# Two-source one-hot comparisons and a split last tile in a DLRM interaction tower

## What was changed

- The comparison that makes a one-hot row group on VectorE becomes a `scalar_tensor_tensor` that compares and then multiplies by a broadcast one, so it has two tensor inputs. ScalarE makes one or two of the eight row groups, in turn. The low part of a table is made in four quarters, interleaved with the comparisons.
- `xt` holds all four tiles (512 samples x 32 slots: vectors 0 to 5 twice, then the rest), and looked-up vectors are copied straight into it; `found` and the copies out of it are gone. The tables have five buffers instead of eight.
- Layer 1 has five steps instead of six. `zt` holds all four tiles; the dense features go into its unused rows, loaded once. VectorE zeroes `zt` at the start.
- Products of tiles 0 and 1 come before the layers of tile 0, and products of tile 2 before the layers of tile 1. The copies of `gram` follow the whole tile's products, no longer each half.
- The last tile is in two parts: the vectors of its first three blocks give products, copies and three layer-1 steps; the rest give late products in two halves and two steps.
- Layer 2 computes samples x 256 with the bias as a one-row product, and layer 3 is one VectorE operation that applies the relu, multiplies by `w3` and accumulates.

```diff
+BUFFERS = 5
+BY_ACT = [2, 1, 2, 1, 2, 1, 2, 1]
+BY_DVE = [ROWS_EACH - n for n in BY_ACT]
+SQUARES = [sum(BY_ACT[:k]) for k in range(K + 1)]
...
+STEPS, EARLY = 5, 3
+LATE = STEPS - EARLY
+EARLY_COLS = VECS - GROUP * STEPS
+LATE_COLS = EARLY_COLS + GROUP * EARLY
+LOWS = [(3, 1), (2, 1 + EARLY)]
+def height(q, early):
+    return DUPS + (EARLY_COLS + EARLY * (q + 1) - 1 if early else LATE_COLS + LATE * (q + 1) - 1)
+SPARES = [(0, height(0, True), 17, 3), (1, height(1, True), 14, 3), (2, height(2, True), 11, 3), (3, height(3, True), 1, 2)]
+BLOCKS = [[9, 10], [11, 12, 13, 14], [15, 16, 17, 18], [19, 20, 21, 22], [23, 24, 25, 26]]
+NB = len(BLOCKS)
+TP = 3
+FIRST = ([("lookup", 0), ("lookup", 1), ("block", 0), ("block", 1), ("lookup", 2), ("block", 2), ("lookup", 3),
+          ("block", 3), ("lookup", 4), ("block", 4)] + [("lookup", k) for k in range(5, K)])
+BEFORE = 2
+LAST = TILES - 1
+EARLY_BLOCKS = 3
+EARLY_ROWS = height(GROUP - 1, True)
...
-        xt = sb("xt", [D, P, QUAD])
-        zt = sb("zt", [P, STEPS, P])
+        xs = sb("xs", [D, B])
+        xt = sb("xt", [D, B, SLOTS])
+        zt = sb("zt", [P, STEPS, TILES, P])
...
+        def z_copies(eng, copy, t, samples, main_done, done):
+            eng.wait_ge(s_gram, t + 1)
+            z_early(copy, t, samples).then_inc(main_done, 1)
+            if t < LAST:
+                z_late(copy, t, samples, 0, GROUPS)
+            eng.wait_ge(main_done, t + 1)
+            z_lows(copy, t, samples).then_inc(done, 1)
+        def z_rest(eng, copy, samples, done):
+            for f in range(2):
+                eng.wait_ge(s_gram, TILES + f + 1)
+                z_late(copy, LAST, samples, GROUPS // 2 * f, GROUPS // 2 * (f + 1)).then_inc(done, 1)
...
+            def last_one_hots(k):
                 act.wait_ge(s_ids[k], 16)
-                act.activation(off[:, k % 2, :], ids_all[:, k, :], ACT.Square,
-                               bias=last_row[:, :]).then_inc(s_off, 1)
-                act.wait_ge(s_off, k + 1)
+                if k >= 1:
+                    act.wait_ge(s_last, k)
                 if k >= 2:
                     act.wait_ge(s_look, k - 1)
-                act.activation(hot[:, k % 2, BY_DVE, :], off[:, k % 2, :], ACT.Relu,
-                               bias=1.0, scale=-1.0).then_inc(s_last, 1)
-            picked_id_loads(act, 0)
+                for n, c in enumerate(range(BY_DVE[k], ROWS_EACH)):
+                    act.activation(off[:, n, :], ids_all[:, k, :], ACT.Square, bias=neg_row[:, c:c + 1]).then_inc(s_off, 1)
+                for n, c in enumerate(range(BY_DVE[k], ROWS_EACH)):
+                    act.wait_ge(s_off, SQUARES[k] + n + 1)
+                    made = act.activation(hot[:, k % 2, c, :], off[:, n, :], ACT.Relu, bias=1.0, scale=-1.0)
+                made.then_inc(s_last, 1)
+            def found(k):
+                act.wait_ge(s_look, k + 1)
+                v = k + 1
+                if v < DUPS:
+                    copy(xt[:, :, v], lookup_bank(k))
+                copy(xt[:, :, DUPS + v], lookup_bank(k)).then_inc(s_found, 1)
...
+            xt_block(act, copy, 1, 0)
+            xt_block(act, copy, 1, 2)
+            z_copies(act, copy, 0, (0, 1), s_main_a, s_za)
+            xt_block(act, copy, 1, 4)
+            z_copies(act, copy, 1, (0, 1), s_main_a, s_za)
+            xt_block(act, copy, 2, 0)
+            relus(0)
+            xt_block(act, copy, 2, 2)
+            xt_block(act, copy, 2, 4)
+            z_copies(act, copy, 2, (0, 1), s_main_a, s_za)
+            relus(1)
+            xt_block(act, copy, 3, 0)
+            relus(2)
+            xt_block(act, copy, 3, 2)
+            z_copies(act, copy, LAST, (0, 1), s_main_a, s_za)
+            xt_block(act, copy, LAST, 4)
+            z_rest(act, copy, (0, 1), s_za)
+            relus(LAST)
...
-                for c in range(BY_DVE):
-                    made = dve.tensor_scalar(hot[:, k % 2, c, :], ids_all[:, k, :],
-                                             row_no[:, c:c + 1], None, ALU.is_equal)
-                    if c in (HALF - 1, BY_DVE - 1):
+                n = 0
+                for c in range(BY_DVE[k]):
+                    made = dve.scalar_tensor_tensor(hot[:, k % 2, c, :], ids_all[:, k, :], row_no[:, c:c + 1],
+                                                    ones[:, 0:1].to_broadcast([P, B]), ALU.is_equal, ALU.mult)
+                    if c in (HALF - 1, BY_DVE[k] - 1):
                         made.then_inc(s_hot, 1)
...
+                    if c >= HALF:
+                        low_quarter(k, n)
+                        n += 1
+                while n < QUARTERS:
+                    low_quarter(k, n)
...
+            def results(t):
+                dve.wait_ge(s_l2, t + 1)
+                dve.scalar_tensor_tensor(h2[:, :], ps2[:, :], 0.0, w3_sb[:, :], ALU.max, ALU.mult,
+                                         accum_out=y_sb[:, t:t + 1]).then_inc(s_y, 1)
...
+            xt_block(dve, dve.tensor_copy, 1, 1)
+            z_copies(dve, dve.tensor_copy, 0, (2, 3), s_main_v, s_zv)
+            xt_block(dve, dve.tensor_copy, 1, 3)
+            z_copies(dve, dve.tensor_copy, 1, (2, 3), s_main_v, s_zv)
+            xt_block(dve, dve.tensor_copy, 2, 1)
+            results(0)
+            xt_block(dve, dve.tensor_copy, 2, 3)
+            z_copies(dve, dve.tensor_copy, 2, (2, 3), s_main_v, s_zv)
+            results(1)
+            xt_block(dve, dve.tensor_copy, 3, 1)
+            results(2)
+            z_copies(dve, dve.tensor_copy, LAST, (2, 3), s_main_v, s_zv)
+            xt_block(dve, dve.tensor_copy, LAST, 3)
+            z_rest(dve, dve.tensor_copy, (2, 3), s_zv)
+            results(LAST)
...
-            def products(f):
-                for g in range(FILL):
...
+            def products(t, groups, rows_used, vectors):
+                v0, v1 = vectors
+                for g in groups:
                     for s in range(GROUP):
-                        b = (f * FILL + g) * GROUP + s
-                        last = pe.matmul(
-                            gram[QUAD * s:QUAD * s + LOW_ROWS, f, g * COLS:(g + 1) * COLS],
-                            xt[:, b, 0:LOW_ROWS], xt[:, b, 1:VECS], start=True, stop=True,
-                            tile_position=(0, QUAD * s))
+                        b = P * t + QUAD * s + g
+                        last = pe.matmul(gram[QUAD * s:QUAD * s + rows_used, g, v0 - 1:v1 - 1],
+                                         xt[:, b, 0:rows_used],
+                                         xt[:, b, DUPS + v0:DUPS + v1], start=True, stop=True,
+                                         tile_position=(0, QUAD * s))
                 last.then_inc(s_gram, 1)
...
+            def all_products(t):
+                blocks_in_xt(t, range(NB))
+                if t >= 1:
+                    z_done(t)
+                products(t, range(GROUPS), QUAD, (1, VECS))
+            def layers(t, steps):
+                layer1(t, 0, steps)
+                layer1(t, 1, steps)
+                for c in range(2, C1):
+                    layer2(t, c - 2)
+                    layer1(t, c, steps)
                 layer2(t, C1 - 2)
                 layer2(t, C1 - 1)
...
+            every = range(STEPS)
+            for k in range(3):
+                transposes(1, k)
+            all_products(0)
+            transposes(1, 3)
+            transposes(1, 4)
+            all_products(1)
+            pe.wait_ge(s_ones, 1)
+            pe.wait_ge(s_spare, 16 * len(SPARES))
             pe.wait_ge(s_w1, 16 * STEPS)
             pe.wait_ge(s_w2, 16)
             pe.wait_ge(s_small, 48)
-            for t in range(TILES - 1):
-                layers(t, (transposes(t + 1, k, True) for k in range(NB)))
-                open_products(t + 1)
-                layer3(t)
-            layers(TILES - 1, ())
-            layer3(TILES - 1)
-def pair_rows():
+            transposes(2, 0)
+            transposes(2, 1)
+            layers(0, every)
+            for k in range(2, NB):
+                transposes(2, k)
+            all_products(2)
+            layers(1, every)
+            transposes(3, 0)
+            transposes(3, 1)
+            z_done(LAST)
+            layers(2, every)
+            transposes(3, 2)
+            blocks_in_xt(LAST, range(EARLY_BLOCKS))
+            products(LAST, range(GROUPS), EARLY_ROWS, (1, LATE_COLS))
+            transposes(LAST, 3)
+            z_done(TILES)
+            for c in range(C1):
+                layer1(LAST, c, range(EARLY))
+            transposes(LAST, 4)
+            blocks_in_xt(LAST, range(EARLY_BLOCKS, NB))
+            for f in range(2):
+                products(LAST, range(GROUPS // 2 * f, GROUPS // 2 * (f + 1)), QUAD, (LATE_COLS, VECS))
+            z_done(TILES + 2)
+            layers(LAST, range(EARLY, STEPS))
```

(72 more changed lines are left out.)

347 lines of the change are left out of this document (138 added, 209 removed).

## The computation

```python
def reference(r_dense_x, ids, tbl_0, ..., tbl_25, W_top1, b_top1, W_top2, b_top2, W_top3):
    # 512 samples, 26 fields, D = 128; r_dense_x [512, 128], ids [512, 26]
    # tbl_f: 1000 rows (8 fields), 1250 (9), 12500 (8) or 125000 (1), each row of 128 fp32
    e = jnp.stack([tbl_0[ids[:, 0]], ..., tbl_25[ids[:, 25]]], axis=1)      # [512, 26, 128]
    combined = jnp.concatenate([e, r_dense_x[:, None, :]], axis=1)          # [512, 27, 128]
    interact = jnp.einsum('bfd,bgd->bfg', combined, combined)
    z = interact[:, _TRIU_I, _TRIU_J]                                       # 351 pairs
    h = jnp.concatenate([z, r_dense_x], axis=1)                             # [512, 479]
    h = jnp.maximum(h @ W_top1 + b_top1, 0.0)                               # [512, 512]
    h = jnp.maximum(h @ W_top2 + b_top2, 0.0)                               # [512, 256]
    return h @ W_top3                                                       # [512, 1]
```

## Baseline

| | |
|---|---|
| time, median of 3 runs | 134.54 us (132.73 to 135.37) |
| time of the profiled execution | 133.75 us |
| its span in the trace | 131.9 us |
| TensorE matmul, busy | 102.8 us (78%) |
| VectorE, busy | 65.7 us (50%) |
| ScalarE, busy | 71.6 us (54%) |
| GpSimd, busy | 80.7 us (61%) |
| granted TensorE clock, mean | 0.871 of full |
| chain that ended last | POOL 53%, PE 18%, issue 15%, DMA 7%, DVE 4% |

### Its profile

How to read it: one execution, slowest core, us unless ns; L and a number is a source line. 1 busy time by engine, 2 the same in 40 slices (tenths; PEclk the granted TensorE clock), 3 DMA queues, 4 the chain that set the end, 5 groups by cost and what they waited for, 6 DMA issues and landing times.

```text
span 131.9 us, 3645 instructions
## 1 busy us (share of the span) xinstructions
PE 102.8 (78%) x1516; PEld 89.5 (68%) x1516; DVE 65.7 (50%) x160; ACT 71.6 (54%) x163; POOL 80.7 (61%) x80
## 2 busy tenths in 40 slices
PE   4989999204999997349998858999655999447991
PEld 4857777104788886339996738997545999447981
DVE  1499999970039910895030796021599011791000
ACT  3495669820138793899121799213599323792222
POOL 2498898887788887777778778778777720000000
PEclk9999999955589999997799985699995599955999
DMA  3999999982121102212213212113122110000000
GB/s 67 315 409 396 384 388 288 356 295 62 46 60 42 40 22 63 60 46 60 67 40 84 58 48 60 47 52 79 52 60 63 41 40 6 21 5 0 5 0 1
DMA packets 7539, 13.94 MB, mean 106 GB/s; under 512 B 2364, under 2 KB 3428, under 8 KB 7524
## 3 DMA queue, kind: packets, MB, share of 16 engines
q1 hardware_dynamic: 5076, 8.73, 19.4%
q0 software_dynamic: 2304, 4.72, 13.3%
q10 hardware_dynamic: 144, 0.26, 0.8%
HBM read 13.71 MB, written 0.00 MB: 104 GB/s over the span
## 4 chain that ended last, share of the span: by engine, by line
POOL 53%; PE 18%; issue 15%; DMA 7%; DVE 4%; POOLq 1%; ACT 1%; DVEq 0%
POOL rows L248 53%; PE hid L425 11%; DMA rows<-tbl,idx 4%; DVE zt L185 3%; PE ps L434 3%; DMA idx<-ids 3%; PE tp L408 2%; PE gram L416 1%; POOLq L71 1%; DVE zt L177 1%; ACT h L322 0%; PE ps L443 0%; DVEq L71 0%; ACT y_sb L256 0%; POOLq L245 0%
## 5 line engine op out<-in xcount | busy, mean ns | idle before, releaser
L248 POOL DMA_INDIRECT rows<-tbl,idx x72 | 79.8, 1108 | 24.8 <-issue 21.3
L425 PE MATMUL hid<-zt,w_sb 128*128 128x128 f32 x192 | 30.6, 328 | 5.2 <-DVE zt L185 5.2
L395 PE MATMUL hid<-hot,part 128*128 128x512 f32 x128 | 33.5, 420 | 0.8 <-ACT part L256 0.8
L425 PEld LDWEIGHTS hid<-zt,w_sb 128*128 128x128 f32 x192 | 29.5, 242 | 5.9 <-issue 5.9
L395 PEld LDWEIGHTS hid<-hot,part 128*128 128x128 f32 x128 | 24.9, 201 | 7.8 <-ACT part L256 1.1
L256 ACT ACTIVATE zt<-gram 26x96 f32<-26x96 f32 (+1 forms) x80 | 24.5, 307 | 10.2 <-PE gram L416 9.2
L349 DVE TENSOR_SCALAR hot<-ids_all,row_no 128x512 fp32r<-128x512 int32 x56 | 22.9, 480 | 13.9 <-PE hid L395 9.7
L416 PE MATMUL gram<-xt 128*29 128x26 f32 x1024 | 15.8, 194 | 7.6 <-issue 5.8
L185 DVE COPY zt<-gram 26x96 f32<-26x96 f32 x64 | 21.0, 328 | 1.0
L408 PE MATMUL tp<-ident,rows 128*128 128x128 f32 x72 | 12.1, 301 | 11.0 <-DMA rows<-tbl,idx 10.9
L416 PEld LDWEIGHTS gram<-xt 128*29 128x29 f32 x1024 | 12.7, 107 | 11.0 <-issue 9.9
(11 more groups left out here) (19 smaller groups left out, 29.2 us busy)
## 6 DMA issues: line engine op xcount, KB each, us to landing
tbl<-picked_tables SPq DMA_DIRECT2D x8, 512.0 KB, 8.1
ids_all<-picked_ids SPq DMA_DIRECT2D x7, 256.0 KB, 8.1
w_sb<-w SPq DMA_DIRECT2D x6, 256.0 KB, 7.6
rows<-tbl,idx POOLq DMA_INDIRECT x72, 2.5
w_sb<-w SPq DMA_DIRECT2D x1, 512.0 KB, 11.0
ids_all<-picked_ids ACTq DMA_DIRECT2D x1, 256.0 KB, 4.4
found<-x_t SPq DMA_DIRECT2D x1, 256.0 KB, 14.3
zt<-x_t SPq DMA_DIRECT2D x12, 18.0 KB
```

Of the source, the lines that this page charges most:

```text
L248: pool.indirect_dma_start(rows[:, t % 2, p - AHEAD, :], None, tables[f][:, :], bass.IndirectOffsetOnAxis(ap=idx[:, t, f:f + 1], axis=0),). ...
L395: last = pe.matmul(lookup_bank(k), part[:, i, n, c, :], hot[:, i, c, :], start=n == 0 and c == 0, stop=n == PARTS - 1 and c == ROWS_EACH - 1)
L425: last = pe.matmul(chunk(c), w1_sb[:, j, c * P:(c + 1) * P], zt[:, j, :], start=j == 0, stop=j == STEPS - 1)
```

## A guess before measuring

Gathers were taken to bound the middle of the kernel before; after lookups near 52 us, TensorE and copies set the pace: layers 2 until 101, early part until 112, then 13 us, span about 125, time 127.0 us, range 119 to 136.

## Timing with the edit

The kernel now needs 8.5% more time.

The kernel after takes 145.55 us (median of 4 runs, 144.38 to 147.3) against 134.33 us for the kernel before, measured with it: a ratio of 1.085, 95% interval 1.068 to 1.102. The medians in this document are of all runs of a kernel; where a ratio is given, it leaves out the runs with a disturbance, which is why a ratio and two medians can differ by a per cent.

The account below looks back on a forecast made before the run.

Parts of the forecast that it names:

- its price of the last tile in two parts: End of the kernel: early products, copies and early steps until 112 us, then 13 us for the rest.
- The last gather ends near 96, two chances in three: Middle: if the two-source comparison stops the slowing, 26 gathers save 0.4 us each; chance two in three.
- the hoped-for 10 us: Gathers in the lookup stage: 26 at 0.4 us less each, about 10 us in all.
- I take 600 ns for the comparison, 5.2 us per table, the lookups end near 52 us: Lookup stage: VectorE needs 5.2 us per table, TensorE 4.2; eight tables end near 52 us, as now.
- the 9.7 us in which the old order was said to wait for a transposed block: Lookup stage of the kernel before: 9.7 us lost, so the dearer comparison still ends near 52 us.
- Products take 3.2 us a tile: TensorE after the lookups: each tile's products cost 3.2 us.
- Layers 2 until 101 us: TensorE before the last tile's early products: layers of tile 2 run from 93 us and end at 101.
- Early products, copies and early steps until 112, then 13 us: Last tile: first part until 112 us, then last block, late products, copies, two steps, layer 2 and output, 13 us.
- if gathers stay slow the tail behind them is cut to about 17 us: End of the kernel: slow gathers end at 106 us, a tail of about 17 us follows, nearly the same time.
- Five steps instead of six save: Layer 1: 4 of 24 products saved per tile, 0.25 us each.
- products ahead of the layers: Tiles 0 to 2: products 1 at 62 us, layers 0 by 77, products 2 until 83, layers 1 until 93.
- The strongest way to the other side: Lookups end at 60 us with gathers still slow, unoverlapped copies add 3 us per tile: 138 us; slower had chance 0.14.

## Looking back

### Why the prediction was wrong

The prediction was 127 us, range 119 to 136; 145.55 us was measured. **The main cause of the loss is the last tile in two parts, and the second is the comparison's own price.** With the last tile whole, and nothing else changed, the kernel takes 138.48 us, 7.1 less; with the one-source comparison back it takes 141.46 us, 4.1 less; with both 134.34 us, which is the kernel before to 1%. Either part alone was enough to keep it slower. The steps of the prediction that failed are its price of the last tile in two parts (24 us from the end of tile 2's layers, 32.1 measured) and its times up to there (101 us, 110.9 measured); together they are the 18 us between its span of 125 and the measured 143.0.

- **"The last gather ends near 96, two chances in three": wrong.** Before, the last gather ended at 106.2 us, after at 104.6. The slow gathers were put down to the comparison alone. The trace after shows that beside two-source comparisons a gather takes 1.02 us instead of 1.25, but that one which a subtraction holds takes 1.35 to 2.37 us. All gathers together were busy for 79.8 us before and 78.0 after; undisturbed, 72 of 0.945 us would be 68.0, so the hoped-for 10 us were most of all there was to gain. With the one-source comparison back in the new kernel the last gather started at 98.5 us, 5.2 us earlier and not later. Gathers that had ended at 96 would not have let the last tile start earlier: TensorE was not through with tile 2 before 110.9.
- **"I take 600 ns for the comparison, 5.2 us per table, the lookups end near 52 us": under-sized.** A comparison took 745 ns, and they started 0.66 us apart. The subtraction in quarters took four pieces 0.34 us apart, 1.4 together, where it took 1.2 whole. (That TensorE needs 4.2 us per table is right, 33.5 us for eight, but 16 x 0.42 is 6.7: the matmuls overlap. And the 9.7 us in which the old order was said to wait for a transposed block are VectorE's; TensorE waited 7.5 us for gathered rows there.) The last lookup ended at 55.7 us, after 50.1 before. The direction was seen, the size was not. With the old comparison the last lookup matmul started at 50.6 us instead of 55.3.
- **"Products take 3.2 us a tile": wrong by 2 us each time.** The figure came from a row of 164 matmuls and their 2.05 us. The gap of 1.8 us before the next 92, which stands in the next row of the same trace, was left out. A tile's products took 4.9 to 6.7 us before, and 5.1 to 5.4 for each of the first three tiles after. There are five sets of them after instead of four.
- **"Layers 2 until 101 us": 110.9.** The products of tile 1, taken at 62 us, started at 69.8, so 7.8 of the 9.9 us had gone by then: 3.7 in the lookups, 2.2 in the products of tile 0, and 1.9 in transposes and waits before and behind them. Most of the rest came with the products of tile 2 (7.5 us for the 6 allowed).
- **"Early products, copies and early steps until 112, then 13 us", and "if gathers stay slow the tail behind them is cut to about 17 us": wrong, and the largest single term.** The 11 and 13 us were 13.6 (110.9 to 124.5) and 18.5 (124.5 to 143.0). The tail behind the last gather was 38.4 us (104.6 to 143.0), after 25.7 before. The 17 us were worked out as if TensorE stood ready when the last rows land. It was still busy with tile 2, so the split had nothing to hide, and its second products, transposed block, copies and waits were plain additional work. The prediction's own sum says as much: its gathers end at 96 us and its layers of tile 2 at 101.
- **Where TensorE is on time, the split costs more still, and a part of that is the clock, which the sum left out.** With the split put into a kernel in which TensorE is ready (with the one-source comparison back and the waits named below mended, tile 2 was done at 101.3 us and the last rows landed at about 101.7), it costs 10.8 us (135.78 against 124.97). In a pair of traces 11.5 us apart this is 7.7 us of work and waits, and about 4 us because the last layers then run at a granted clock of 0.50, that is 1.2 GHz, where they have 1.00 without it. The clock was still full in the second products, in which TensorE was in use for 2.5 of 4.5 us; it then waited 1.8 us and had the lower clock for the 8.7 us behind, though it was busy in 8.6 of them. The Trainium skill, "TensorE: Matmul & The Clock Gate", "Part 1: The HAM clock gate", says that the array's clock is at half after an idle stretch; the trace agrees so far, with 1.22 us for a pair of layer-2 matmuls behind that wait against 0.69.
- **"Five steps instead of six save", "products ahead of the layers": right, but given back.** With both costly parts undone, putting the layers first again costs 9.6 us (143.9 against 134.34; 7.3 by the fastest runs). What gave it back was, first, a later start of the first products, 54.6 us against 50.6 before, with both costly parts undone. ScalarE had more to do there: each looked-up vector is copied into xt at 1.16 us where the copy into `found` took 0.60, and five of them twice, and it makes twelve row groups instead of eight. With one row group per table again, the time fell by 1.8 us, a gain of about 1% that is hardly clear of the noise. Second, the copies of z behind a whole tile's products, rightly foreseen as no longer overlapped, made TensorE wait 5.3 us twice. With ScalarE at one row group, the last looked-up vector copied for tile 0 first, tile 1's transposes between the last lookups, two relus between the copies of z and the early layer-1 steps ahead of the late copies, the kernel takes 124.97 us, 0.946 of the kernel before, which is what the prediction had hoped for from the change as it stood. Whether some of these edits would have helped the kernel before as much was not tried.
- **The strongest way to the other side, lookups until 60 us and unoverlapped copies, 138 us:** it named both rightly, put the lookups 4 us too late (55.7) and missed the split. That 138 us is what the kernel with a whole last tile took (138.48) is chance: there the lookups ended near 54.

The Trainium skill, "SBUF — State Buffer", section "Who interferes with whom", says that GpSimd and VectorE share a second pair of ports as an exclusive lock, and that a VectorE instruction in a two-port mode contends for it, as does one with two SBUF inputs against a GpSimd instruction that reads SBUF. The traces agree that VectorE holds gathers back, and that such a gather ends 0.8 us after the subtraction it met (23.82 against 23.02 us). They do not agree that every instruction with two SBUF inputs holds it alike: the two-source comparison, whose second input is one broadcast column, let gathers through in 1.02 us, and with the one-source comparison a gather of 1.09 us lay beside three subtraction pieces. That the subtraction plays a part could be read in the trace of the kernel before, where this gather ended 0.9 us behind it:

```profile
15.86 1.22 DVE L357 TENSOR_TENSOR part<-tbl,part 128x1024 fp32r<-128x1024 f32 x1
15.96 2.02 POOL L248 DMA_INDIRECT rows<-tbl,idx  x1 [0.30 <-issue]
```

What stays open is why the gathers of the new kernel are faster with the one-source comparison, and what kept one gather waiting for 17.8 us when the subtraction was made a one-source multiplication. For the first, the traces show that VectorE was idle for 5.5 of the 28 us from 12 to 40 us with the one-source comparison, and for none with the other. For the second, a VectorE without a gap is not enough, since it had none in the kernel after either. The runs show when a held gather ends (0.8 to 0.9 us after the subtractions it met, or after VectorE stopped), not the rule by which one is let in.

### What to carry to other kernels

Before splitting a stage in two to hide a wait, look at whether the engine that would start early is free by then: here TensorE was 4.6 us behind the rows it was meant to wait for, and the split cost 7.1 us (10.8 where it was on time). No run has a TensorE that waits long for the last rows, so what the split is worth there is not shown. Price a new form of an instruction on the engine that runs it before counting what it gives to a neighbour, and ask whether that neighbour's finish is still on the path. When parts of a change are taken back one by one and the sum comes out at the old time, the rest of the change may still hold a gain: here a kernel 9 us faster came out of it, once waits that the trace names were mended.

### What was not expected of the hardware

- With the subtraction made a one-source multiplication, one indirect gather took 17.8 us beside a VectorE that had no gap for 17 us, against 0.94 us undisturbed. Beside a VectorE that had no gap for 28 us, but made subtractions, none took over 2.4 us.
- Cutting a 1.22 us subtraction into four pieces back to back (1.42 us together) did not help gathers; the longest rose from 2.41 to 2.62 us.
- Products with 8 columns and 18 columns took the same time: 4.5 and 4.8 us for 256 matmuls, 2.0 and 2.4 us of it a gap. Such a gap, in one piece or in several, stands in every set of products of both kernels (0.5 to 2.1 us), and the trace puts it down to "issue". What fills it was not tried.
